# Five blocks of 250 user rows in place of 250, 500 and 500, with a new order on every engine

## The chip, the cores and the metric

The kernel runs as one program on all 8 cores of one Trainium2 chip. Each core does the same work on its own 1250 of the 10000 rows; no core waits for another. The time is that of the slowest core, in device microseconds (us). Inside a core, TensorE (PE), VectorE (DVE), ScalarE (ACT), GpSimd (POOL) and the queue that starts transfers (SyncE, SP) each run their own list of instructions strictly in order, and meet at semaphores.

## The reference

For 10000 users and 10000 items with 128 features:

```python
h = item_feat @ W_item.T + b_item
b = layernorm(x) @ W_user.T + b_user
x = x + relu(adj @ h + b)                       # adj is 10000 x 10000
l = layernorm(x)
logits = l @ Wg + bg + bias                     # 8 experts
top2 -> softmax over the two -> combine[t, e]
hid = relu(einsum('td,edh->teh', l, W1) + b1)   # 8 experts x 256
out = x + einsum('ted,te->td', einsum('teh,ehd->ted', hid, W2) + b2, combine)
```

The adjacency is 400 MB in all, 50 MB a core. All of it is computed to fp32 accuracy: each operand is split into a rounded part (`_hi`) and the rest (`_lo`), and one product is three matmuls, hi*hi, lo*hi and hi*lo.

## The kernel before, in words

**Blocks.** A core's 1250 users are cut into blocks, which are the columns of every matmul: `WIDTHS = (250, 500, 500)`. Block by block the kernel (1) sums `adj @ h` over 79 tiles of 128 items into one PSUM bank, one product (three matmuls) a tile; (2) adds the user part, takes the norm, and finds the two experts and their weights; (3) runs the feed-forward part in 16 chunks of 128 hidden rows, each with one product of the first layer (`hid`), a weighing by DVE, a split, and one product of the second layer (`y`, or the bank of `acc` that is free in the last block). So there are 79 adjacency products and 32 feed-forward products a block, each as wide as the block.

**The adjacency's way.** A chunk is 128 x 1000 numbers, 500 KB: 4 tiles at 250 users, 2 tiles at 500. SP loads it into `raw` (6 places), ACT makes `adj_hi` (5 places), DVE or, for the chunks in `ADJ_LOW_BY_POOL`, POOL makes `adj_lo` (4 places), and PE uses both. A place is free again when the chunk before it there is used up. There are 100 chunks, before and after.

**h.** The item features come in 20 groups (256 KB each), PE makes four tiles of `h` from each, DVE adds the bias (L841), ACT and DVE split it (L658, L852). This goes on beside the adjacency products of block 0, which need `h` tile by tile. The feed-forward weights come in 8 pieces of 256 KB. The small first transfers are `start` (128 KB), the rows of x for block 0 (125 KB) and the constants (206 KB, with two of 16 KB behind them).

**What happens between blocks.** After the last tile of a block: `x1T` (DVE, L985), its transposes into `turn_a` (PE), the statistics (DVE), the root (POOL, L766), the norm, the transposes into `turn_b`, the gate (L545), the choice of experts on DVE (L906 to L937), the transposes of the weights into `turn_b` (L504), and their spread over 128 rows (L567). Only then can a hidden chunk of that block be weighed.

**What sets the order.** Tables of numbers. Each engine walks through slots `s = -PRE ... SLOTS-1` and issues at each slot whatever carries that number: `ADJ_AT` is the slot of each adjacency tile, `LAYER1[b][k]`, `WEIGH[b][k]`, `SPLIT_HI`, `SPLIT_LO`, `LAYER2` those of a chunk's steps, `LOAD_ITEM`, `LOAD_ADJ`, `W_LOAD` those of the transfers. A slot is not a time: it only says what stands ahead of what on each engine. `HIGH_BY_VECTOR` and `LOW_BY_VECTOR` list the chunks whose splits DVE makes; ACT makes the other high parts and POOL the other low parts.

Of the kernel before, what the change touches and what calls it, by code (L numbers as in the profile page):

```python
# [28 lines left out]
WIDTHS = (250, 500, 500)  # L29
# [8 lines left out]
TILES = -(-N // P)  # L38
# [9 lines left out]
ADJ_LOW_BY_POOL = (6, 16, 17, 30, 54)  # L48
# [24 lines left out]
PRE = 24  # L73
LOAD_ITEM = [-24, -24, -23, -23, -23, -21, -21, -21, -21, -21, -21, -9, 13, 24, 27, 27, 32, 50, 50, 57]
LOAD_ADJ = [-24, -24, -24, -24, -18, -18, -17, -16, -16, -16, -1, 14, 17, 17, 40, 44, 44, 48, 64, 65, 65, 65,
    65, 65, 78, 79, 81, 81, 81, 81, 88, 88, 97, 97, 97, 97, 97, 99, 99, 99, 104, 119, 121, 126, 127, 127, 128,
    129, 129, 136, 137, 137, 141, 141, 141, 141, 141, 141, 142, 142, 142, 142, 142, 142, 142, 146, 146, 146,
    146, 146, 146, 146, 149, 149, 149, 150, 153, 159, 163, 184, 184, 186, 186, 186, 186, 186, 200, 200, 201,
    201, 204, 207, 207, 212, 213, 213, 227, 229, 232, 247]
LOAD_X_FIRST = -24  # L80
LOAD_SMALLS = -24
H_MADE = [-24, -24, -24, -12, -11, 2, 2, 2, 17, 21, 23, 23, 23, 32, 37, 39, 48, 52, 56, 57]
H_FULL = [-24, -21, -21, -13, -6, -4, 2, 4, 5, 12, 15, 22, 30, 42, 42, 43, 50, 56, 56, 57]
H_HIGH = [-14, -14, -11, -7, -7, -7, 4, 5, 5, 5, 10, 21, 25, 35, 40, 48, 69, 69, 69, 74]
H_LOW = [-18, -15, -10, -10, -3, 10, 11, 11, 12, 12, 20, 35, 43, 52, 54, 56, 56, 56, 66, 71]
HI_AT = [-24, -23, -19, -9, -2, 0, 2, 11, 11, 11, 13, 15, 18, 28, 45, 45, 45, 50, 52, 69, 73, 73, 74, 74, 75,
    75, 75, 78, 78, 81, 84, 97, 97, 103, 105, 105, 106, 106, 107, 110, 114, 118, 118, 119, 123, 125, 125, 126,
    126, 127, 134, 134, 138, 138, 144, 144, 144, 144, 144, 151, 161, 161, 161, 161, 162, 167, 167, 167, 170,
    171, 171, 175, 176, 176, 176, 184, 184, 184, 184, 184, 186, 190, 193, 200, 200, 200, 200, 203, 203, 206,
    206, 209, 209, 212, 212, 219, 225, 225, 225, 232]  # L90
LO_AT = [-24, -23, -3, -3, -3, -3, -3, 15, 15, 15, 28, 29, 48, 49, 49, 49, 56, 56, 64, 68, 70, 73, 75, 75, 79,
    81, 82, 84, 89, 89, 93, 93, 96, 96, 96, 96, 101, 102, 111, 112, 118, 118, 118, 118, 118, 120, 120, 126,
    128, 128, 136, 139, 140, 140, 146, 147, 147, 147, 147, 153, 153, 153, 155, 159, 167, 167, 169, 169, 172,
    175, 176, 176, 176, 181, 183, 184, 185, 185, 188, 192, 193, 193, 193, 193, 193, 193, 209, 210, 215, 219,
    219, 224, 224, 224, 224, 225, 225, 231, 231, 231]
ADJ_AT = list(range(ADJ_SLOTS))

ONE, TWO, TAIL_SLOT = TILES, 2 * TILES, 3 * TILES
SMALLS = -23
SMALLS_LOW = -16  # L100
X_STATS_FIRST = -24
LOAD_X = [None, 67, 136]
LOAD_XT = [54, 131, 213]
X_BIAS = [55, 161, 232]
X_STATS = [None, 75, 139]
X_ROOT = [None, 87, 140]
X_SHIFT = [12, 108, 144]
X_NORM = [14, 121, 153]
TURN_X = [28, 123, 157]
XLN_LO = [34, 135, 162]  # L110
USER = [71, 157, 164]
X1 = [73, 167, 245]
TURN_X1 = [79, 169, 241]
X1_SHIFT = [81, 174, 248]
X1_NORM = [79, 174, 296]
TURN_LN = [89, 179, 257]
LN_LO = [92, 183, 265]
GATE = [93, 188, 261]
ROUTE_TOP = [95, 190, 266]
ROUTE_EXP = [105, 189, 262]  # L120
TURN_C = [110, 197, 276]
SPREAD = [112, 199, 282]
RESULT = [218, 283, 429]
STORE = [233, 255, 376]
X1_ROOT = [91, 189, 246]
# [1044 lines left out]
```

## Time and profile before

| | |
|---|---|
| time, median of 3 runs | 266.22 us (266.08 to 267.12) |
| the profiled execution's own time | 264.57 us |
| its span on the slowest core (core 2) | 262.8 us |
| spans of the 8 cores | 255.7 to 262.8 us |
| PE busy | 231.9 us, 88% |
| DVE busy | 210.3 us, 80% |
| ACT busy | 153.7 us, 58% |
| POOL busy | 83.0 us, 32% |
| HBM read | 59.49 MB, 229 GB/s over the span |

The span runs from the first to the last instruction of one core. Busy is the union of an engine's instructions. A matmul's row shows its whole way through the array, so matmuls overlap in the records: the pace of PE is the distance between two starts, not the length of one row. "Granted clock" (PEclk) is the share of full speed that TensorE was given in a stretch; its two levels are 1.2 and 2.4 GHz. In brackets stands an engine's idle time just before an instruction, and what ended it.

### The profile page before, as it was taken

To read this page: it belongs to the slowest core of one execution; us is meant where nothing else is said; L and a number is where in the kernel's file an instruction comes from. 1 tells how busy PE (TensorE), PEld (TensorE's weight loads), DVE (VectorE), ACT (ScalarE), POOL (GpSimd) and SP (SyncE) were. 2 spreads that over 40 slices of the span, in tenths; PEclk is the share of its full clock that TensorE was granted. 3 is DMA by queue.
4 is the path that set the end of the run, shared out by engine and by line. 5 is a ranking of instruction groups with operands and counts; after the bars stand their busy time and mean duration, and the time that the engine had idled before them with its cause. 6 is when DMAs were issued, how large, how long until landed. Compare 5 with 4: busy or idle time off the path is not lost.

```text
span 262.8 us, 3790 instructions; the slowest of 8 cores (255.7 to 262.8 us)
## 1 busy us (share of the span) xinstructions
PE 231.9 (88%) x1258; PEld 199.0 (76%) x1258; DVE 210.3 (80%) x374; ACT 153.7 (58%) x212; POOL 83.0 (32%) x59
## 2 busy tenths in 40 slices
PE   2449975399899897979999999999999999999994
PEld 2349975399887675758888888888888888887883
DVE  1458869349699639799988989999699997998882
ACT  1156548344785475579576875977496672326540
POOL 0100300302604071277016400221016424854882
PEclk9957999899999997999999999999999999999999
DMA  6999996997999998999999999999888930000001
GB/s 126 280 315 324 249 312 149 248 307 198 322 275 267 218 330 250 281 305 275 298 350 285 272 302 371 254 318 364 264 297 257 319 126 0 1 4 11 28 0 39
DMA packets 20305, 60.38 MB, mean 230 GB/s; under 512 B 2311, under 2 KB 4036, under 8 KB 20286
## 3 DMA queue, kind: packets, MB, share of 16 engines
q1 hardware_dynamic: 20286, 60.14, 74.6%
q8 instruction: 10, 0.16, 0.2%
q14 instruction: 9, 0.07, 0.1%
HBM read 59.49 MB, written 0.64 MB: 229 GB/s over the span
## 4 chain that ended last, share of the span: by engine, by line
PE 72%; DMA 11%; DVE 8%; issue 4%; SPq 3%; ACT 2%; DVEq 0%; ACTq 0%
PE acc L484 16%; PE acc L485 15%; PE acc L486 15%; DMA items<-itemT_dram 7%; PE hid L498 5%; DVE adj_lo L826 4%; DMA raw<-adjT_dram 4%; PE hid L484 3%; PE hid L485 3%; PE hid L486 3%; PE y L484 2%; PE y L485 2%; PE y L486 2%; PE y L498 2%; DVE hid L841 1%
## 5 line engine op out<-in xcount | busy, mean ns | idle before, releaser
L658 ACT ACTIVATE adj_hi<-raw 128x1000 fp32r<-128x1000 f32 (+1 forms) x115 | 109.8, 973 | 58.5 <-DMA raw<-adjT_dram 29.7
L826 DVE TENSOR_TENSOR adj_lo<-raw,adj_hi 128x1000 fp32r<-128x1000 f32 (+1 forms) x93 | 116.4, 1292 | 15.6 <-ACT adj_hi L658 14.2
L484 PE MATMUL acc<-adj_hi,h_hi 128*128 128x500 f32 (+1 forms) x234 | 86.4, 369 | 4.0 <-DVE adj_lo L826 2.9
L485 PE MATMUL acc<-adj_lo,h_hi 128*128 128x500 f32 (+1 forms) x234 | 83.2, 355 | 0.0
L486 PE MATMUL acc<-adj_hi,h_lo 128*128 128x500 f32 (+1 forms) x234 | 83.0, 355 | 0.0
L770 POOL TENSOR_TENSOR hid_lo<-hid_sb,hid_hi 128x500 fp32r<-128x500 f32 (+1 forms) x24 | 34.8, 1462 | 74.4 <-ACT hid_hi L658 71.3
L484 PEld LDWEIGHTS acc<-adj_hi,h_hi 128*128 128x128 f32 x234 | 45.2, 193 | 11.6 <-ACT adj_hi L658 4.3
L486 PEld LDWEIGHTS acc<-adj_hi,h_lo 128*128 128x128 f32 x234 | 44.8, 192 | 6.0
L485 PEld LDWEIGHTS acc<-adj_lo,h_hi 128*128 128x128 f32 x234 | 45.2, 193 | 4.3
L498 PE MATMUL hid<-x1T,items 128*128 128x128 f32 x120 | 20.9, 331 | 19.1 <-DMA items<-itemT_dram 18.8
L498 PEld LDWEIGHTS hid<-x1T,items 128*128 128x128 f32 x120 | 18.6, 237 | 20.4 <-issue 11.6
L787 POOL TENSOR_TENSOR adj_lo<-raw,adj_hi 128x1000 fp32r<-128x1000 f32 x5 | 12.0, 2402 | 41.9 <-PE acc L486 32.3
L658 ACT ACTIVATE hid_hi<-hid_sb 128x500 fp32r<-128x500 f32 (+1 forms) x30 | 15.1, 516 | 14.2 <-DVE hid_sb L952 8.1
L952 DVE SCALAR_TENSOR_TENSOR hid_sb<-hid,minus_b,wgt_sb 128x250 f32<-128x250 f32 (+1 forms) x32 | 18.3, 600 | 2.6 <-issue 1.6
L841 DVE TENSOR_TENSOR hid<-hid,x1T 128x512 f32<-128x512 f32 x15 | 10.4, 696 | 11.1 <-PE hid L498 11.1
L770 POOL TENSOR_TENSOR adj_lo<-raw,adj_hi 128x500 fp32r<-128x500 f32 x11 | 15.5, 1424 | 9.1 <-ACT adj_hi L658 9.0
L766 POOL TENSOR_TENSOR rstd<-var_eps,minus_half 128x4 f32<-128x4 f32 x6 | 7.8, 1307 | 24.1 <-DVE var_eps L871 23.9
L658 ACT ACTIVATE h_hi<-hid 128x512 fp32r<-128x512 f32 x15 | 8.7, 591 | 9.2 <-DVE hid L841 9.2
L775 POOL TENSOR_TENSOR w_lo<-x1T,w_hi 128x512 fp32r<-128x512 f32 x4 | 7.1, 1768 | 14.5 <-ACT w_hi L658 14.5
L484 PE MATMUL hid<-ln_hi,w_hi 128*128 128x250 f32 (+1 forms) x32 | 10.8, 338 | 0.0
L484 PE MATMUL y<-hid_hi,w_hi 128*128 128x250 f32 (+1 forms) x32 | 10.7, 335 | 0.0
L485 PE MATMUL y<-hid_lo,w_hi 128*128 128x250 f32 (+1 forms) x32 | 10.7, 335 | 0.0
(128 smaller groups left out, 277.5 us busy)
## 6 DMA issues: line engine op xcount, KB each, us to landing
raw<-adjT_dram SPq DMA_DIRECT2D x97, 500.0 KB, 6.3
items<-itemT_dram SPq DMA_DIRECT2D x19, 256.0 KB, 9.7
x1T<-w_dram SPq DMA_DIRECT2D x4, 256.0 KB, 7.5
xT_sb<-w_dram SPq DMA_DIRECT2D x4, 256.0 KB, 6.9
xT_sb<-xT_dram SPq DMA_DIRECT2D x2, 250.0 KB, 5.8
raw<-adjT_dram SPq DMA_DIRECT2D x2, 250.0 KB, 5.5
x_rows<-x_dram SPq DMA_DIRECT2D x2, 224.0 KB
raw<-adjT_dram SPq DMA_DIRECT2D x1, 375.0 KB, 6.8
```

What stands on the lines that cost most here:

```text
L484: pe.matmul(out, hi, m_hi, start=start, stop=False)
L485: pe.matmul(out, hi, m_lo, start=False, stop=False)
L486: return pe.matmul(out, lo, m_hi, start=False, stop=stop)
L498: mm = pe.matmul(h_sums[g % len(h_sums)][:, t * D:(t + 1) * D], items[:, g % ITEMS, t * P:(t + 1) * P], wiT, start=True, stop=True)
L658: return act.activation(out, in_, ACT.Copy)
L766: pool.tensor_tensor(rstd[:, i, :], var_eps[:, i, :], minus_half[:, :], ALU.pow).then_inc(rooted, 1)
L770: pool.tensor_tensor(place(lows, b, k), place(weighted, b, k), place(highs, b, k), ALU.subtract).then_inc(hid_lo_made, 1)
L775: pool.tensor_tensor((w1_lo, w2_lo)[i % 2][:, quarter(i // 2)], w_raw[i], (w1_hi, w2_hi)[i % 2][:, quarter(i // 2)], ALU.subtract).then_in ...
L787: last = pool.tensor_tensor(adj_lo[:, c % LO_RING, 0:n], raw[:, c % RING, 0:n], adj_hi[:, c % HI_RING, 0:n], ALU.subtract)
L826: last = dve.tensor_tensor(adj_lo[:, c % LO_RING, 0:n], raw[:, c % RING, 0:n], adj_hi[:, c % HI_RING, 0:n], ALU.subtract)
L841: dve.tensor_tensor(h, h, b_item.broadcast_to([P, n, D]), ALU.add).then_inc(h_full, 1)
L952: dve.scalar_tensor_tensor(out=place(weighted, b, k), in0=place(sums, b, k), scalar=minus_b[:, k:k + 1], in1=wgt_sb[:, b % 2, 0:w], op0=AL ...
```

## The change

The block widths become five times 250, so all adjacency and feed-forward products are 250 wide. The number of adjacency chunks stays 100, and each block's last chunk is 750 wide before the split of its final tile. Every order table is new, and counts two slots a tile of 250 users. `X_AFTER` is not used anywhere. Per-part buffers shrink with `Q`, the most 125-row parts that a block has, from 4 to 2. No function changes. The diff, cut to its core:

```diff
-WIDTHS = (250, 500, 500)
+WIDTHS = (250, 250, 250, 250, 250)
-ADJ_LOW_BY_POOL = (6, 16, 17, 30, 54)
+ADJ_LOW_BY_POOL = (13, 18, 68)
-PRE = 24
+PRE = 26
+X_AFTER = tuple(range(BLOCKS))
-LOAD_ITEM = [-24, -24, -23, -23, -23, -21, -21, -21, -21, -21, -21, -9, 13, 24, 27, 27, 32, 50, 50, 57]
+LOAD_ITEM = [-21, -20, -11, -7, -6, -3, -3, -3, -3, -3, -3, 19, 47, 49, 54, 54, 62, 104, 107, 115]
-ADJ_AT = list(range(ADJ_SLOTS))
+ADJ_AT = [2, 3, 4, 6, 8, 10, 12, 14, 16, 18, 20, 22, 24, 26, 28, 30, 32, 34, 36, 38, 40, 42, 44, 46, 48, 50,
...
-    [270, 272, 281, 285, 293, 300, 302, 303, 322, 329, 347, 371, 373, 373, 373, 374],
+    [878, 878, 879, 879, 888, 888, 888, 907, 907, 907, 915, 919, 921, 937, 937, 937],
...
-HIGH_BY_VECTOR = [(8, 15), (), (14,)]
-LOW_BY_VECTOR = [(4, 5, 8, 10, 11, 12), (14, 15), (3, 5, 7, 13, 14)]
-SLOTS = TAIL_SLOT + 193
+HIGH_BY_VECTOR = [(8, 11, 15), (1, 12, 15), (5, 10), (4,), (10,)]
+LOW_BY_VECTOR = [(), (15,), (13,), (0, 1, 3, 5, 9, 10), (4, 12, 13, 14)]
+SLOTS = 1040
```

The first place is the start of SP's list, the queue of transfers. `raw` is the adjacency, `items` the item features from which `h` is made. Before:

```order
L455 DMA x1T<-start_dram 128x256
L406 DMA items<-itemT_dram 128x512 x2
L423 DMA x_rows<-x_dram 112x256
L423 DMA x_rows<-x_dram 13x256
L415 DMA raw<-adjT_dram 128x1000 x4
L466 DMA cst<-consts_dram 128x411
L467 DMA x1T<-selector_dram 32x128
L468 DMA b_sum<-b_rows_dram 32x128
L406 DMA items<-itemT_dram 128x512 x9
```

After:

```order
L483 DMA x1T<-start_dram 128x256
L443 DMA raw<-adjT_dram 128x1000 x3
L434 DMA items<-itemT_dram 128x512 x3
L494 DMA cst<-consts_dram 128x411
L495 DMA x1T<-selector_dram 32x128
L496 DMA b_sum<-b_rows_dram 32x128
L434 DMA items<-itemT_dram 128x512 x2
L443 DMA raw<-adjT_dram 128x1000 x3
```

Three chunks of the adjacency now stand ahead of the first item group, and three more ahead of the sixth.

The second place is PE's list after the last adjacency tile of all, around the transposes of the last block's expert weights (`turn_b<-cst,comb_two`). `hid<-ln_hi` and `y<-hid_hi` are the layers of the block before the last, `hid<-adj_hi` and `acc<-adj_hi` those of the last block, whose parts lie in the adjacency's buffers. Before:

```order
L484 MATMUL hid<-adj_hi,w_hi 128x500
L485 MATMUL hid<-adj_lo,w_hi 128x500
L486 MATMUL hid<-adj_hi,w_lo 128x500
L484 MATMUL hid<-adj_hi,w_hi 128x500
L485 MATMUL hid<-adj_lo,w_hi 128x500
L486 MATMUL hid<-adj_hi,w_lo 128x500
L484 MATMUL y<-hid_hi,w_hi 128x500
L485 MATMUL y<-hid_lo,w_hi 128x500
L486 MATMUL y<-hid_hi,w_lo 128x500
L504 MATMUL turn_b<-cst,comb_two 32x125 x4
```

After:

```order
L512 MATMUL y<-hid_hi,w_hi 128x250
L513 MATMUL y<-hid_lo,w_hi 128x250
L514 MATMUL y<-hid_hi,w_lo 128x250
L532 MATMUL turn_b<-cst,comb_two 32x125 x2
L512 MATMUL y<-hid_hi,w_hi 128x250
L513 MATMUL y<-hid_lo,w_hi 128x250
L514 MATMUL y<-hid_hi,w_lo 128x250
L512 MATMUL y<-hid_hi,w_hi 128x250
L513 MATMUL y<-hid_lo,w_hi 128x250
L514 MATMUL y<-hid_hi,w_lo 128x250
L595 MATMUL turn_b<-combT,select 128x250
L512 MATMUL hid<-adj_hi,w_hi 128x250
```

Counted over the whole piece, from the last adjacency tile to the spread of the last block's weights: before, PE has 21 products there (18 of block 1, with two more of it behind the spread, and 3 first-layer products of block 2), in the order 2, then `x1T`'s transposes, 8, the norm's transposes, 4, the gate, 6, the weights' transposes, 1, the spread. After, it has 17, all of block 3: 1, 10, 2, 2, 2 in the same five gaps. No first-layer product of the last block stands ahead of the spread any more.

## Rows read from the trace of the kernel before

**Rows 1.** Busy time by stage (windows): us, instructions, granted clock, DMA share, GB/s.

```profile
0.00:9.00 9.00, 3.90 (x16) 3.56 (x16) 2.37 (x13) 1.28 (x1) 0.41 (x6) 1.00 0.72 161
9.00:17.00 8.00, 0.51 (x3) 0.29 (x2) 2.43 (x5) 2.21 (x4) 0.92 (x1) 0.72 0.96 299
...
38.00:50.00 12.00, 4.76 (x37) 4.38 (x37) 8.40 (x10) 8.86 (x14) 1.27 (x1) 1.00 0.78 188
...
78.00:98.00 20.00, 18.50 (x91) 14.76 (x91) 13.52 (x28) 12.23 (x16) 7.15 (x5) 1.00 0.95 275
98.00:120.00 22.00, 18.43 (x79) 13.90 (x80) 20.06 (x44) 14.41 (x22) 8.23 (x6) 0.92 0.92 279
120.00:221.00 101.00, 101.00 (x507) 85.94 (x506) 92.90 (x143) 70.77 (x94) 29.45 (x19) 1.00 0.86 278
```

**Rows 2.** PE timeline, starts of products at 250 and at 500 columns.

```profile
70.38 0.28 PE L484 MATMUL acc<-adj_hi,h_hi 128*128 128x250 f32 x1
...
77.05 0.28 PE L484 MATMUL acc<-adj_hi,h_hi 128*128 128x250 f32 x1
...
246.56 0.38 PE L484 MATMUL hid<-adj_hi,w_hi 128*128 128x500 f32 x1
...
258.62 0.38 PE L484 MATMUL acc<-adj_hi,w_hi 128*128 128x500 f32 x1
```

**Rows 3.** Timelines of PE and ACT, the start and the waits for items.

```profile
5.11 4.11 PE L498 MATMUL hid<-x1T,items 128*128 128x128 f32 x16 [5.11 <-DMA items<-itemT_dram]
16.71 2.08 PE L498 MATMUL hid<-x1T,items 128*128 128x128 f32 x8 [7.49 <-DMA items<-itemT_dram]
...
50.10 2.05 PE L498 MATMUL hid<-x1T,items 128*128 128x128 f32 x8 [5.12 <-DMA items<-itemT_dram]
...
54.42 1.05 PE L498 MATMUL hid<-x1T,items 128*128 128x128 f32 x8
...
15.82 0.31 ACT L658 ACTIVATE select<-x1T 32x128 fp32r<-32x128 f32 x1 [4.99 <-DMA x1T<-selector_dram]
```

**Rows 4.** Groups by shape, of DVE and of POOL: count, busy us, mean ns, idle before.

```profile
L826 DVE TENSOR_TENSOR adj_lo<-raw,adj_hi 128x1000 fp32r<-128x1000 f32 x92 | 115.7, 1299 | 15.6 <-ACT adj_hi L658 14.2 <-PE acc L486 1.2
L952 DVE SCALAR_TENSOR_TENSOR hid_sb<-hid,minus_b,wgt_sb 128x500 f32<-128x500 f32 x16 | 11.2, 730 | 0.0
L952 DVE SCALAR_TENSOR_TENSOR hid_sb<-hid,minus_b,wgt_sb 128x250 f32<-128x250 f32 x16 | 7.1, 469 | 2.6 <-issue 1.6 <-PE hid L486 1.0
L770 POOL TENSOR_TENSOR hid_lo<-hid_sb,hid_hi 128x250 fp32r<-128x250 f32 x10 | 13.1, 1320 | 42.1 <-ACT hid_hi L658 39.0 <-DVE hid_hi L960 3.0
```

**Rows 5.** Timelines of POOL and DVE: low parts beside each other and alone.

```profile
93.63 2.36 POOL L787 TENSOR_TENSOR adj_lo<-raw,adj_hi 128x1000 fp32r<-128x1000 f32 x1 [8.95 <-ACT adj_hi L658]
...
133.46 0.73 POOL L770 TENSOR_TENSOR hid_lo<-hid_sb,hid_hi 128x250 fp32r<-128x250 f32 x1 [8.48 <-ACT hid_hi L658]
...
88.65 1.20 DVE L826 TENSOR_TENSOR adj_lo<-raw,adj_hi 128x1000 fp32r<-128x1000 f32 x1 [0.33 <-PE acc L486]
...
96.19 2.12 DVE L826 TENSOR_TENSOR adj_lo<-raw,adj_hi 128x1000 fp32r<-128x1000 f32 x1 [6.00 <-ACT adj_hi L658]
```

**Rows 6.** Timelines after the last adjacency tile, of PE, DVE and POOL.

```profile
220.74 0.38 PE L526 MATMUL acc<-adj_hi,h_hi 128*128 128x500 f32 x1
222.30 0.60 PE L504 MATMUL turn_a<-cst,x1T 128*125 128x128 f32 x4
236.25 0.59 PE L504 MATMUL turn_b<-cst,comb_two 125*32 125x125 f32 x4
...
221.16 0.74 DVE L985 SCALAR_TENSOR_TENSOR x1T<-acc,minus_b,xT_sb 128x500 f32<-128x500 f32 x1 [1.22 <-PE acc L526]
232.26 0.19 DVE L906 TENSOR_TENSOR logits<-turn_a,gate_bias 125x32 f32<-125x32 f32 x1
259.48 0.74 DVE L972 TENSOR_TENSOR x1T<-acc,x1T 128x250 f32<-128x250 f32 x2 [2.61 <-PE acc L486]
...
225.19 1.01 POOL L766 TENSOR_TENSOR rstd<-var_eps,minus_half 128x4 f32<-128x4 f32 x1
```

## What I predict, and how

> **What bounds the kernel now.** I read the table of busy time by stage first. In the 101 us from 120 to 221 PE is busy 101.0 us, at full clock, while DVE is busy 92.9 and the DMA share is 0.86 [rows 1]. Nothing makes PE wait there. After 221 the transfers are over and PE runs on with gaps of no size until its last product [rows 2, 6]. The time that PE loses lies ahead of 120 us: 5.1 us idle in the first stretch, 7.5 in the second, 7.2 in 38 to 50, 1.5 in 78 to 98 and 3.6 in 98 to 120, 24.9 in all [rows 1]. The timeline says for what: item groups, three times, that stand in the queue behind other transfers [rows 3]. After such a gap PE also runs slowly: 8 item matmuls start over 2.08 and 2.05 us at 16.7 and 50.1, where they take 1.05 at 54.4, and the granted clock of that stretch is 0.72 [rows 1, 3]. I put this at some 7 us over the four gaps (2.3 + 2.6 + 1.3 + 1.0). So 32 us are lost before 120, and from there the kernel's time is PE's work.
>
> So the questions are: does narrower work cost PE more, how much of the 32 us comes back, and is the end of the last block covered as well as before.
>
> **PE's work.** At 250 columns 19 products start within 6.67 us, 0.351 us each; at 500 columns 18 within 12.06 us, 0.670 each [rows 2]. Two of the first cost 0.032 us more than one of the second. The change turns 156 adjacency products, 64 of the feed-forward part and 2 user products from 500 to 2 x 250: 222 x 0.032 = 7.1 us. Two more sets of transposes, gate, spread and bias for the same number of parts: each change of kind adds about 0.1 us, a dozen more of them, 1.2 us. Sum: +8.3 us of PE, with certainty in the sign.
>
> The Trainium skill weighs this otherwise. "TensorE: Matmul & The Clock Gate", section "Back-to-back issue gap", has N/2.4 + 2.5 ns for the warm gap, so halving a matmul costs only 2.5 ns: an estimate of 666 x 2.5 ns = 1.7 us in place of 7.1. The trace disagrees (117 ns at 250, 223 ns at 500), so the sum goes by the rows.
>
> **Where the last adjacency tile now stands.** Before, it starts at 220.74 [rows 6], with 32 feed-forward products of block 0 and 12 of block 1 done. After, 96 of blocks 0 to 2 and 15 of block 3 stand ahead of it (front's count: 17 follow). Adjacency: 390 x 0.351 - (78 x 0.351 + 156 x 0.670) = +5.0. Feed-forward: 111 x 0.351 - (32 x 0.351 + 12 x 0.670) = +19.7. Others +1.2. So 246.6 if as much is lost ahead of it as before.
>
> **The end.** Before, 42.1 us lie between that start and the span's end, all filled. After, the last block has a chain of its own, at half the width. From the tile's start: x1 begins at 0.4 (221.16 against 220.74), takes 0.5; transposes to 1.4; statistics with two parts, some 1.1; root 1.0 plus its release (POOL, 1.01 at 225.19) to 3.7; shift and two rows of the norm, with weighings of block 3 queued between on DVE, to 4.9; PE is then just through its 11 products (3.9 us). Norm's transposes, copy, gate to 6.3. From the gate's end to finished expert weights DVE needed 232.26 to 236.25 (where their transposes start) with four parts, 4.0 us [rows 6]; with two parts 4 short instructions fewer, 3.4. So weights' transposes at 9.7, but PE has only 2 products (0.7 us) between gate and them: 2.7 us idle. Before, 6 products of 0.67 stood there. Two more products and the spread, to 10.9. Then 32 products, 11.2 us, plus one or two small waits for the first weighing, 1 us; then the same close as before: 258.62 + 0.67 to 262.8 is 3.5 us. In all 26.7, against 42.1.
>
> The low parts of the last block are the unknown there. POOL makes 12 of 16. A 250-wide one took 0.73 us alone and 1.32 in the mean [rows 4, 5]: 8.8 to 15.8 us beside PE's 11.2. DVE has only 16 weighings there (7.5 us), so I take the near end, 0.8 to 0.9, which PE's products hide. At the mean the end comes 4 to 5 us later.
>
> Sum without any change at the start: 246.6 + 26.7 = 273.3, or 10.5 us over the span of before. This is what the first 120 us must give back.
>
> **The start.** Transfers land about in order. Before, start + 2 item groups (0.64 MB) land at 5.1 us, and all up to the selector (some 3.0 MB) at 15.8 [rows 3]: 4.5 us per MB. Now three chunks stand ahead of the first items: 0.13 + 1.5 + 0.26 MB, so the first item matmul at about 10.8, not 5.1. But the next groups follow at once, and the first four tiles can run behind them. The sixth group stands behind another 1.5 MB; 4.85 MB at the 299 GB/s of the second stretch [rows 1] is 22 us, and PE has by then 5 groups and 4 tiles (8 us with the slow clock): one gap of 3. At 22 us the new order is 1.5 us ahead of the old. The 7.2 us in 38 to 50 came from items 13 to 16 (the wait before 50.1 [rows 3]), which stand in SP's list behind a chunk whose place waits for a low part by POOL; now no chunk under 13 is POOL's, and the four groups are asked for sooner, though still behind 1.5 MB. I expect a gap of 2 to 3, and less slow clock: 4 us back. From 78 to 120 the feed-forward products of block 0 start after 19 tiles of 0.35 instead of 15 to 18 of 0.67, which helps PE when the adjacency is late: 2 us back of the 5.1. Together 7.5. The bounds: 0 (DVE, below, takes it all), and 16 (only the unavoidable start and half of the rest stay).
>
> **DVE.** 80 weighings x 0.469 = 37.5 against 16 x 0.469 + 32 x 0.730 = 30.9: +6.6 [rows 4]. Five expert choices at 3.4 against three at 4.0: +5. Chunks at the blocks' ends +2, splits about 0, small operations +2. So 210 becomes about 226, at an unchanged 92 full chunks. Without h that is 39 us a block beside PE's 42: 0.94, where the stretch from 120 has 0.92 [rows 1]. It is tight, not over. POOL's low parts are 68 where they were 35, though half as wide. Beside one of them a chunk took 2.12 us instead of 1.20 [rows 5], so they are paid by DVE. I add 2 us of PE waits in the middle.
>
> The Trainium skill has this too: the "GPSIMD Engine Reference", "Key points", says that GpSimd shares its SBUF interfaces with VectorE, with contention for instructions with two SBUF inputs. By that rule the trace agrees, and the third case below is its result.
>
> **Forecast.** 262.8 + 10.5 - 7.5 + 2 = 267.8 or so, 5 us over the span of before, with its own range of 263.5 to 272. The profiled execution took 264.57, 1.8 over its span, and the median of the runs is 266.22. Moved onto the median: 271.3 us, slower by 1.9%.
>
> **The rivals.**
> 1. Faster, because the early losses go. For it: 32 us are lost before 120, and the narrow blocks bring other work for PE 6 us sooner. If only 16 of the 32 stay, the span is 273.3 - 16 + 1 = 258.3, and the time 261.7. It decides from 10.5 + waits in the middle, so from 12 us regained of 32. Against it: the first items land 5.7 us later, and DVE, which must add the bias to the first `h` before anything else can go on, starts as much later with the same work for block 0.
> 2. DVE and POOL bind the middle. For it: 0.94 is near 1, and a POOL part beside every second DVE instruction stretches both. If the mean of the 92 chunks rises from 1.30 to 1.40 (9 us) and PE waits for 8 of it, the time is 271.3 + 6 to 8 = 278.
> 3. The end: POOL's low parts at 1.32 us each bind the last block, PE's products wait for 4.6 us: 276.
> 4. The order hides nothing new, and the transfers bind as before: the start gives back nothing, 271.3 + 5 = 276 to 279, counted with the second.
>
> **How the numbers follow.** My forecast 0.50, the first rival 0.24, the second with the fourth 0.18, the third 0.08. About 0.5% (1.3 us) is what can be told from no change. Faster by more than that: most of the first rival, 0.21. Within it: its rest and the low flank of mine, 0.10. Slower: 0.69. The range leaves out the last tenth on each side: 262 to 279.
>
> **What would show it.** Right: 250-wide products 0.35 us apart all through; the last adjacency tile at 239 to 243; 25 to 28 us from there to the end; an idle PE of 2 to 3 us ahead of the last weights' transposes; the first item matmul near 11 us; DVE busy near 226. Wrong: PE waits for `adj_lo` that add up to over 5 us between 120 and the last tile (second rival), waits of the last `y` products for POOL (third), or a total PE idle before 120 under 14 us (first).

## The result, and the profile after

The changed kernel takes 271.74 us in the median of 4 runs (270.14 to 273.3), the kernel before 266.67 in the same comparison (266.08 to 267.58): a ratio of 1.0187, with a 95% interval of 1.0115 to 1.0258. The profiled execution took 273.3 us, its slowest core (core 0) 271.4. It is the longest of its four, and that of before (264.57) was shorter than all runs beside it; the two spans differ by 8.6 us where the medians differ by 5.1. So a single pair of traces overstates the change. Below I use the medians over the 8 cores too; they come from the same two executions, so they overstate it as well, though by less.

First the stages, core 0 of the changed kernel; the columns are those of [rows 1].

```profile
0.00:9.00 9.00, 0.00 (x0) 0.00 (x0) 1.22 (x6) 1.28 (x1) 0.30 (x5) 1.00 0.73 177
9.00:17.00 8.00, 5.38 (x32) 5.21 (x32) 2.31 (x4) 1.66 (x3) 0.00 (x0) 1.00 1.01 308
...
38.00:50.00 12.00, 7.66 (x52) 7.05 (x51) 8.10 (x16) 5.29 (x9) 4.12 (x3) 0.82 0.84 280
78.00:98.00 20.00, 16.79 (x138) 15.74 (x137) 15.08 (x39) 11.79 (x18) 4.54 (x6) 1.00 0.92 249
98.00:120.00 22.00, 20.06 (x156) 19.24 (x155) 18.02 (x26) 14.86 (x25) 13.37 (x12) 0.92 0.86 246
120.00:244.00 124.00, 123.37 (x1050) 122.79 (x1050) 114.64 (x242) 80.43 (x130) 52.52 (x48) 1.00 0.76 237
```

PE does nothing for 9 us and then catches up. Of the 7.2 us that were idle from 38 to 50, 4.3 are left. From 78 to 120, 5.2 us are idle on this core, as many as before. From 120 to the last adjacency tile PE has 0.63 us without work, beside a DVE busy for 0.92 of the time.

Then PE's timeline, core 0.

```profile
11.57 4.48 PE L526 MATMUL hid<-x1T,items 128*128 128x128 f32 x24 [11.57 <-DMA items<-itemT_dram]
...
46.26 2.05 PE L526 MATMUL hid<-x1T,items 128*128 128x128 f32 x8 [4.34 <-DMA items<-itemT_dram]
...
88.12 1.06 PE L609 MATMUL y<-xT_sb,wgt_sb 128*32 128x128 f32 x8 [0.92 <-DMA xT_sb<-w_dram]
...
106.43 1.39 PE L609 MATMUL y<-xT_sb,wgt_sb 128*32 128x128 f32 x8 [1.94 <-DMA xT_sb<-w_dram]
...
244.19 0.28 PE L554 MATMUL acc<-adj_hi,h_hi 128*128 128x250 f32 x1
...
254.14 0.60 PE L532 MATMUL turn_b<-cst,comb_two 125*32 125x125 f32 x2 [2.78 <-DVE comb_two L965]
...
255.81 0.41 PE L595 MATMUL turn_b<-combT,select 128*128 128x250 f32 x1
...
264.04 0.28 PE L512 MATMUL acc<-adj_hi,w_hi 128*128 128x250 f32 x1
...
265.79 0.28 PE L512 MATMUL acc<-adj_hi,w_hi 128*128 128x250 f32 x1
```

The wait for items that answers the 5.12 of [rows 3] is 4.34 long; it is for group 12 (counted from 0), where before it was for group 13. New are waits of the weight folds for their pieces (L609). The last adjacency tile starts at 244.19, against 220.74 [rows 6]; from it to the end are 27.2 us, against 42.1, and in them PE stands still for 2.78 us ahead of the weights' transposes. That wait is 2.78 or 2.79 on all 8 cores. What comes behind it is not the same on all. On cores 2 and 6 the clock stays at its upper level and the end is 25.93 us long; on the other six it falls during the wait or within 1.3 us behind it, and the end is 27.2 to 28.5 us long. Two stretches of 5 us behind the wait, of core 2 and of core 1 (columns of [rows 1]):

```profile
246.00:251.00 5.00, 5.00 (x44) 5.00 (x43) 3.52 (x10) 3.33 (x9) 2.38 (x4) 1.00 0.07 26
249.00:254.00 5.00, 4.92 (x24) 4.87 (x25) 2.18 (x7) 1.94 (x5) 1.16 (x2) 0.50 0.00 0
```

PE has 24 matmuls in core 1's, at the lower level, and 44 in core 2's. On core 0, from 264.04, 5 products of the last block start within 1.75 us, 0.350 each.

The groups that answer [rows 4] (columns as there), DVE and POOL:

```profile
L854 DVE TENSOR_TENSOR adj_lo<-raw,adj_hi 128x1000 fp32r<-128x1000 f32 x92 | 113.5, 1260 | 7.5 <-ACT adj_hi L686 3.9 <-PE acc L514 3.4
L980 DVE SCALAR_TENSOR_TENSOR hid_sb<-hid,minus_b,wgt_sb 128x250 f32<-128x250 f32 x64 | 27.9, 470 | 6.1 <-ACT wgt_sb L686 3.8 <-issue 1.7 <-POOL hid_lo L798 0.2
L798 POOL TENSOR_TENSOR hid_lo<-hid_sb,hid_hi 128x250 fp32r<-128x250 f32 x56 | 57.9, 1048 | 48.9 <-ACT hid_hi L686 36.9 <-DVE hid_hi L988 11.7
L798 POOL TENSOR_TENSOR adj_lo<-raw,adj_hi 128x250 fp32r<-128x250 f32 x12 | 8.9, 774 | 6.6 <-ACT adj_hi L686 6.5
```

DVE's chunks became shorter, 1.26 us for 1.30, and the 12 low parts of the last block by POOL take 0.77 each. DVE is busy for 222.3 us in all, POOL for 95.9.

**The medians of the 8 cores**, in us, from the profiled executions. "Slow" is the time by which the clock was short, the length of a window times what its granted clock lacks to 1, worked out core by core and averaged; it is the most that PE can have lost by it. (The profiled executions of e3 and of the repeat fell into a slower state, which comes with any kernel now and then, and are left out.)

| kernel | last adjacency tile | from it to the end | PE idle before 120 | slow, 0 to 78 | slow, 78 to 120 | slow, from 210 |
|---|---|---|---|---|---|---|
| before | 218.0 | 42.0 | 25.7 | 3.6 | 0.2 | 0.3 |
| after | 239.7 | 27.3 | 21.8 | 2.9 | 1.8 | 1.8 |
| e1 (before, matmuls in halves) | 221.5 | 42.3 | 25.8 | 4.7 | 0.6 | 0.1 |
| e6 (before, narrow matmuls) | 222.7 | 42.8 | 27.1 | 3.8 | 0.0 | 0.1 |
| e2 (after, four products moved) | 238.3 | 27.2 | 20.4 | 2.9 | 1.8 | 0.9 |
| e7 (after, items 12 to 15) | 237.4 | 26.6 | 20.8 | 2.2 | 1.2 | 1.1 |
| e8 (after, both item moves) | 237.2 | 27.5 | 18.4 | 2.6 | 1.0 | 2.2 |
| e4 (after, weight pieces) | 240.1 | 27.4 | 21.8 | 2.8 | 3.0 | 2.2 |
| e10 (after, root earlier) | 240.2 | 27.5 | 20.5 | 3.4 | 2.8 | 2.4 |
| e11 (e10 and e8 together) | 238.1 | 27.8 | 18.6 | 3.5 | 1.7 | 2.3 |
| e5 (before, items 13 to 15) | 214.9 | 42.3 | 24.3 | 4.0 | 0.2 | 0.2 |
| e9 (e5 again) | 213.9 | 42.1 | 23.0 | 3.2 | 0.0 | 0.1 |

e5 and e9 are the same kernel: two executions of one kernel can lie 1 us apart in the first and the third column, and smaller differences there say little.

The sum for the change: the tile comes 21.7 us later; idle time fell by 3.9 before 120 and rose by 0.3 behind it (0.6 for 0.3); the clock was short for 0.9 us more up to 210. That leaves 24.4 us of PE work moved or added ahead of the tile (up to 25.3 if the slow clock cost less than its most), and 14.7 saved behind it. In all +7.0. The spans of the other runs give +5 to +7 for a median core.

Over the whole span, in the means of the 8 cores: it is 7.5 us longer. Idle time is the same, 29.1 us for 29.4, because the gap at the end took what the start gave back. The clock was short for 6.5 us, where it had been 4.1. So at least 5.4 us of the 7.5 are additional work of PE, and up to 2.4 are the slow clock.

### The profile page after: what moved, and what is told of

Its sections match the earlier page's. It is cut to its first block, busy times and chain, and to the rows that moved or that the text cites. A ratio compares the mean times of both kernels' runs of the same rounds, so it can differ in the third digit from the quotient of the medians.

```text
span 271.4 us, 5378 instructions; the slowest of 8 cores (261.8 to 271.4 us)
## 1 busy us (share of the span) xinstructions
PE 239.3 (88%) x1930; PEld 233.7 (86%) x1930; DVE 222.3 (82%) x460; ACT 157.2 (58%) x253; POOL 95.9 (35%) x94
## 4 chain that ended last, share of the span: by engine, by line
PE 64%; DMA 18%; DVE 8%; POOL 3%; issue 2%; ACT 1%; SPq 1%; DVEq 0%; ACTq 0%
PE acc L512 14%; PE acc L513 13%; PE acc L514 13%; DMA items<-itemT_dram 8%; DMA xT_sb<-w_dram 8%; PE hid L526 5%; DVE adj_lo L854 4%; PE hid L512 3%; PE hid L513 3%; PE hid L514 3%; PE y L512 3%; PE y L514 2%; PE y L513 2%; DMA raw<-adjT_dram 2%; POOL adj_lo L798 1%
## 5 line engine op out<-in xcount | busy, mean ns | idle before, releaser
L512 PE MATMUL acc<-adj_hi,h_hi 128*128 128x250 f32 x390 | 113.7, 291 | 2.4 <-DVE adj_lo L854 2.3
L513 PE MATMUL acc<-adj_lo,h_hi 128*128 128x250 f32 x390 | 110.0, 282 | 0.0
L514 PE MATMUL acc<-adj_hi,h_lo 128*128 128x250 f32 x390 | 109.9, 282 | 0.0
L512 PEld LDWEIGHTS acc<-adj_hi,h_hi 128*128 128x128 f32 x390 | 75.0, 192 | 4.1 <-issue 3.5
L513 PEld LDWEIGHTS acc<-adj_lo,h_hi 128*128 128x128 f32 x390 | 75.3, 193 | 0.0
L798 POOL TENSOR_TENSOR hid_lo<-hid_sb,hid_hi 128x250 fp32r<-128x250 f32 x56 | 57.9, 1048 | 48.9 <-ACT hid_hi L686 36.9
L514 PEld LDWEIGHTS acc<-adj_hi,h_lo 128*128 128x128 f32 x390 | 74.9, 192 | 0.0
L686 ACT ACTIVATE hid_hi<-hid_sb 128x250 fp32r<-128x250 f32 x55 | 21.6, 408 | 24.8 <-PE y L514 14.7
L980 DVE SCALAR_TENSOR_TENSOR hid_sb<-hid,minus_b,wgt_sb 128x250 f32<-128x250 f32 x64 | 27.9, 470 | 6.1 <-ACT wgt_sb L686 3.8
L512 PE MATMUL y<-hid_hi,w_hi 128*128 128x250 f32 x64 | 18.7, 292 | 0.2 <-POOL hid_lo L798 0.2
```

The costliest lines, as they stand in the source:

```text
L512: pe.matmul(out, hi, m_hi, start=start, stop=False)
L513: pe.matmul(out, hi, m_lo, start=False, stop=False)
L514: return pe.matmul(out, lo, m_hi, start=False, stop=stop)
L686: return act.activation(out, in_, ACT.Copy)
L798: pool.tensor_tensor(place(lows, b, k), place(weighted, b, k), place(highs, b, k), ALU.subtract).then_inc(hid_lo_made, 1)
L980: dve.scalar_tensor_tensor(out=place(weighted, b, k), in0=place(sums, b, k), scalar=minus_b[:, k:k + 1], in1=wgt_sb[:, b % 2, 0:w], op0=AL ...
```

## The experiments

**The change again.** Nothing is edited.

> The changed kernel itself, timed again beside the kernel before and the three others on one chip, so that they can be compared. Expected 1.019 of before, 271 to 272 us. The last adjacency tile on the slowest core between 240 and 245 us, PE idle ahead of the last block's weights' transposes 2.8 us, PE idle ahead of 120 us some 25 us.

Measured: 270.02 us against 265.71, ratio 1.0155 (1.0115 to 1.0195). By the two measurements the change is slower by 1.5 to 1.9%, with intervals that reach from 1.1 to 2.6%.

**e1 and e6, the width by itself.** Both take the kernel before and issue 632 of its 666 wide matmuls (all but 34 that open a bank) in halves of 250 columns. e1 puts the halves of a matmul side by side, with the same weights; e6 does all three matmuls on one half first, then on the other, as blocks of 250 do. Order and buffers stay. The core of e1, with `parts` the two halves:

```diff
+                for p in parts:
+                    pe.matmul(out[:, p], hi, m_lo[:, p], start=False, stop=False)
+                for p in parts:
+                    mm = pe.matmul(out[:, p], lo, m_hi[:, p], start=False, stop=stop and p is parts[-1])
```

and of e6:

```diff
+                for p in parts:
+                    if not start:
+                        pe.matmul(out[:, p], hi, m_hi[:, p], start=False, stop=False)
+                    pe.matmul(out[:, p], hi, m_lo[:, p], start=False, stop=False)
+                    mm = pe.matmul(out[:, p], lo, m_hi[:, p], start=False, stop=stop and p is parts[-1])
```

> The kernel before with its order untouched, but each 500-wide matmul of a product issued as two of 250 columns (all but the ones that start a sum: 632 of 666). It pays for the narrow matmuls and nothing else. My theory: a 250-wide matmul takes 117 ns of PE and a 500-wide one 223, so 632 x 10.7 ns = 6.7 us more, 273 us, ratio 1.025; a little less where PE has slack before 120 us. Rival, from the section Back-to-back issue gap in the Trainium skill: 632 x 2.5 ns = 1.6 us, 268 us, ratio 1.006. If it comes out under 1.01, the price of the change is in the end and the middle, not in the width.

> The kernel before, its order untouched, with the same 632 of 666 wide matmuls split into halves as in the run that split each matmul by itself (that one took 0.9% more, its products 0.680 us apart), but now half a product after the other: hi*hi, hi*lo, lo*hi on the first 250 columns, then on the second, which is the sequence of weights that the changed kernel has. If the sequence of weights sets the price of a narrow matmul, the products lie 0.70 us apart and the time is 6 to 7 us over before (ratio 1.024). If the changed kernel's 0.351 a product has another cause, they lie 0.68 apart again and the ratio is 1.009 as there.

PE's timeline of e1, core 1, the first matmul of two products and the fifth behind it:

```profile
251.68 0.39 PE L488 MATMUL acc<-adj_hi,w_hi 128*128 128x250 f32 x2
...
255.08 0.39 PE L488 MATMUL acc<-adj_hi,w_hi 128*128 128x250 f32 x2
```

and of e6, core 3, where a product has two of these rows:

```profile
250.78 0.28 PE L490 MATMUL acc<-adj_hi,w_hi 128*128 128x250 f32 x1
...
251.14 0.28 PE L490 MATMUL acc<-adj_hi,w_hi 128*128 128x250 f32 x1
...
252.87 0.38 PE L487 MATMUL hid<-adj_hi,w_hi 128*128 128x500 f32 x1
```

5 products in 3.40 us are 0.680 each in e1; 3 products in 2.09 are 0.697 in e6; whole ones took 0.670 [rows 2], two of the changed kernel 0.70. The times: e1 267.74 us, 1.0092 (1.0056 to 1.0128), +2.4; e6 269.6, 1.0135 (1.0085 to 1.0184), +3.6. Both kernels load weights 1890 times, so the number of loads doesn't tell them apart. Of the 0.032 us that a product pays for its width, 0.010 go to the additional matmuls and 0.017 more to the change of weights at every one of them. The Trainium skill, "TensorE: Matmul & The Clock Gate", section "Back-to-back issue gap", has 2.5 ns beside the columns' own time for a single matmul: e1 shows 10 ns for 3 more matmuls, 3.3 each, near it, e6 27 for 3, 9 each. Here the rule comes near only where the weights stay.

Both times miss my expectations. e1 was expected at 1.025, with its products as dear as the changed kernel's; they were not. For e6 the pace came as expected, and with it 6 to 7 us; only 3.6 us came (2.3 to 4.9), and by the table 4.7 ahead of the tile and 0.8 behind it, of which 1.4 are idle time. Why the pace of the last products is not paid in full over the whole kernel stays open.

**e2, the gap of 2.78 us.** Four first-layer products of the last block are moved ahead of the weights' transposes, and the high and low parts of its norm with them.

```diff
-LN_LO = [168, 364, 512, 679, 848]
-LN_HI = [161, 349, 517, 678, 860]
-    [878, 878, 879, 879, 888, 888, 888, 907, 907, 907, 915, 919, 921, 937, 937, 937],
+LN_LO = [168, 364, 512, 679, 817]
+LN_HI = [161, 349, 517, 678, 814]
+    [833, 833, 833, 833, 888, 888, 888, 907, 907, 907, 915, 919, 921, 937, 937, 937],
```

> The changed kernel, with four first-layer products of the last block moved ahead of the transposes of its expert weights, and the norm's high and low parts made ahead of the expert choice, so that PE has 1.4 us more to do in the 2.8 us gap of the end. If the gap costs what it lasts, it shrinks to 1.4 us plus 0.7 us by which the choice starts later: gain 0.5 to 1.4 us. If it also costs the clock (the products behind it are 0.21 instead of 0.12 us apart on seven of eight cores in the changed kernel's profile for some 3 us), a shorter gap gives 2 to 3 us. Rival: the end is bound by POOL's low parts, and filling the gap gives nothing.

Measured: 270.34 us, 1.0164 (1.0119 to 1.021): no gain. PE's timeline, core 2:

```profile
249.45 0.39 PE L512 MATMUL y<-hid_hi,w_hi 128*128 128x250 f32 x1 [0.94 <-POOL hid_lo L798]
...
253.03 0.39 PE L532 MATMUL turn_b<-cst,comb_two 125*32 125x125 f32 x2 [0.86 <-DVE comb_two L965]
...
255.31 0.38 PE L512 MATMUL hid<-adj_hi,w_hi 128*128 128x250 f32 x1 [1.05 <-DVE raw L980]
```

One wait of 2.78 became three, 2.85 together. The products that were moved are missing behind the spread, where the fifth now waits until a bank is weighed. The end is 27.2 us long in the median of the cores, for 27.3, but this is two effects that cancel. On the cores whose clock stayed up the end is 26.9 to 27.0 us long (four cores), where it was 25.93 (two cores): the transposes of the weights come 10.8 to 11.2 us behind the tile, for 9.95, so the chain of the norm and the experts got longer. In return the clock fell on four cores in place of six, and was short for 1.7 us on each of them, where it had been 1.7 on four cores and 3.4 on two. In the changed kernel 1.7 us of slow clock go with an end 1.3 to 1.5 us longer, 3.4 us with one 2.5 to 2.6 us longer. (The expectation counts the fall on seven cores; the record of the clock has it on six.) So where the clock falls, the gap of 2.78 us costs more than it lasts; splitting it won some of this back and lost it to the longer chain.

**e3, e7 and e8, the early item groups.** All on the changed kernel: e3 asks for the first two groups ahead of the three chunks, e7 for groups 12 to 15 (counted from 0) right behind group 11, e8 for both.

The diff is that of e8; e3 has its first two numbers alone, e7 the four 20 alone.

```diff
-LOAD_ITEM = [-21, -20, -11, -7, -6, -3, -3, -3, -3, -3, -3, 19, 47, 49, 54, 54, 62, 104, 107, 115]
+LOAD_ITEM = [-26, -26, -11, -7, -6, -3, -3, -3, -3, -3, -3, 19, 20, 20, 20, 20, 62, 104, 107, 115]
```

> The changed kernel, with the first two item groups asked for ahead of the first three adjacency chunks, as before the change. If the late first item (11.6 us) costs time, the first item matmuls start near 5 us, and up to 3 us come back at the end: 269 us. If the third and following groups set the pace anyway, as in the kernel before, PE waits 6 us there instead, and the time stays within 1 us of the changed kernel's.

> The changed kernel, with the item groups 12 to 15 asked for ahead of chunks 10 to 12. The wait for items ahead of 46 us (4.3 us, and slow clock behind it) should go, block 0 end 3 to 4 us earlier. If nothing later takes it back, 267 us, ratio 1.003. Rival: the folds wait for the weight pieces, whose chain starts at the end of block 0 and moves with it, so nothing is taken back there, but DVE is then the next limit: gain of 1 us or less, ratio 1.012 and more.

> After, with both changes of item loads together: the first two item groups ahead of the three chunks, and groups 13 to 16 right behind group 12 instead of 28 to 35 slots later. Alone, each took the median last adjacency tile of the 8 cores from 239.7 (239.1 in the second profiled run of after) to 237.8 and 237.4. If idle PE before 120 us simply adds up, both together should bring some 3.5 us over after: last tile (median of cores) near 235.5, the time near 267 to 268, ratio to before 1.005 to 1.008. If the first 78 us are bound by DVE's work for h and the low parts, as PE's waits for adj_lo and h_lo in the second of these kernels suggest (1.98, 1.02, 0.43 and 1.97 us), the two gains are one and the same: last tile again at 237 to 238, time 269 to 270, ratio 1.012 to 1.016. In both cases the 27 us from the last tile to the end stay.

Measured: e3 270.12 us, 1.0151 (1.0105 to 1.0198); e7 269.34, 1.0143 (1.009 to 1.0196); e8 269.03, 1.0165 (1.0135 to 1.0196). None is clear of the changed kernel's 1.0155 to 1.0187; in e3 and e7 too it was the rival that came, not the gain. PE's waits in e8, core 2:

```profile
5.00 3.75 PE L526 MATMUL hid<-x1T,items 128*128 128x128 f32 x16 [5.00 <-DMA items<-itemT_dram]
14.10 2.08 PE L526 MATMUL hid<-x1T,items 128*128 128x128 f32 x8 [5.34 <-DMA items<-itemT_dram]
19.35 0.55 PE L512 MATMUL acc<-adj_hi,h_hi 128*128 128x250 f32 x1 [1.47 <-DVE adj_lo L854]
25.98 1.16 PE L526 MATMUL hid<-x1T,items 128*128 128x128 f32 x8 [1.03 <-DVE h_lo L880]
```

The first items come 7 us sooner than on the same core of the changed kernel, and the next wait for items is 5.34 us long: what is asked for first lands first, and the rest as much later. After 19 us PE waits for DVE. e8 took 3.4 us of idle time out of the first 120 (18.4 for 21.8), and the tile comes 2.5 us sooner, yet the time is within the measurement of the changed kernel's. So the early item loads hold at most a little of what is lost; e8's second theory, that the two gains are one, fits better than the sum.

**e4, the weight pieces.** On core 0 of the changed kernel the folds wait 0.92, 0.78 and 1.94 us for pieces 3, 5 and 7, which come one after another through one buffer. e4 loads these three ahead of their time into places of the item features that are free by then. The waits that guard these places change with it, on SP and, not in the cut below, on POOL, whose low part of block 0's hidden chunk 1 then waits until all pieces are folded and split.

```diff
-W_LOAD = [7, 12, 142, 202, 202, 210, 216, 220]
+W_LOAD = [7, 12, 142, 160, 202, 175, 216, 190]
+        for i in (3, 5, 7):
+            w_raw[i] = items[:, 8 + i // 2, :]
```

> The changed kernel, with the feed-forward weight pieces 3, 5 and 7 loaded into three of the item places that are free by then, earlier, instead of one after the other into the place of xT. In the changed kernel each of the last three folds waits for its piece (0.9, 0.8 and 1.9 us, the last with slow clock behind it), because piece 5 can only be asked for when piece 3 is used up. If that chain is where the earlier end of block 0 is lost again, PE idle between 78 and 120 falls from 5.1 us to about 1.5 and the time by 3 to 5 us, to 266 to 268. Rival: the adjacency, which these pieces now compete with for transfers, arrives later instead, and the time stays within 1 us of the changed kernel's.

Measured: 272.83 us, 1.0247 (1.0193 to 1.0301): no gain, and rather slower than the changed kernel, which neither theory had. The waits for pieces are gone, but one ahead of them grew. PE's timeline of e4, core 2:

```profile
80.14 0.40 PE L531 MATMUL turn_b<-cst,rows 125*128 125x125 f32 x2 [4.22 <-ACT rows L710]
```

Over the 8 cores e4 waits 1.03 to 4.22 us there (mean 2.7), the changed kernel 1.03 to 2.48 (mean 1.5). The clock was short for 3.0 us from 78 to 120, for 1.8. And core 0 was the exception: on the seven others PE's idle time from 78 to 120 was 0 to 2.2 us in the changed kernel to begin with (2.8 to 6.1 before, over the 8 cores).

**e10 and e11, the gap at 76 us and the clock.** After block 0's last tile POOL makes the root behind a low part of a weight piece. DVE, ACT, POOL and PE of the changed kernel, core 3:

```profile
76.62 0.16 DVE L906 SCALAR_TENSOR_TENSOR shift<-moments,rstd 125x2 f32<-125x2 f32 x1 [1.86 <-POOL rstd L794]
...
77.38 0.79 ACT L711 ACTIVATE rows<-turn_a,shift,rstd 125x128 f32<-125x128 f32 x2
...
74.65 1.29 POOL L803 TENSOR_TENSOR w_lo<-x1T,w_hi 128x512 fp32r<-128x512 f32 x1 [7.85 <-ACT w_hi L686]
75.90 0.69 POOL L794 TENSOR_TENSOR rstd<-var_eps,minus_half 128x2 f32<-128x2 f32 x1
...
78.32 0.45 PE L532 MATMUL turn_b<-cst,rows 125*128 125x125 f32 x2 [2.48 <-ACT rows L711]
```

Behind this wait the same core's clock is at its lower level for much of a stretch full of work:

```profile
78.00:87.00 9.00, 8.21 (x44) 7.96 (x45) 6.80 (x18) 4.74 (x8) 0.00 (x0) 0.62 0.90 183
```

e10 puts the root ahead of that low part, and one `adj_hi` behind the rows; e11 adds the item loads of e8.

```diff
-    136, 139, 139, 175, 181, 181,
+    136, 139, 150, 175, 181, 181,
-W_LOW = [-2, 34, 156, 226, 257, 265, 269, 270]
+W_LOW = [-2, 34, 184, 226, 257, 265, 269, 270]
```

> After, with one change for the norm of block 0: POOL makes the root ahead of a low part of a weight piece (1.28 us) that stood before it, and ACT makes the normed rows ahead of one adj_hi (1.04 us). In the trace of after this is where PE waits 1.03 to 2.48 us near 76 us, and on 6 of 8 cores a slow clock costs 1.3 to 3.4 us between 78 and 120 us (mean 1.8; before 0.2). If the slow clock there is the answer to that gap, the wait falls to some 0.5 us, the slow clock of that stretch to under 0.7 us in the mean of the cores, and the last adjacency tile comes 1.5 to 2.5 us sooner: ratio near 1.007 to 1.010, 267 to 268 us. If the clock falls for the whole stretch of small transposes, gate and folds and not for this gap, the wait alone goes (1 us at most): ratio 1.012 to 1.016.

> The same, with the item groups 0 and 1 and 13 to 16 asked for sooner as well, that is every change of the start that was tried on after. If PE's idle time and slow clock ahead of 120 us are what is left to gain, last adjacency tile at 234 to 235 in the median of the cores, ratio 1.000 to 1.006, 265 to 267 us: the bounds of what the start can give back. If DVE binds the first 78 us, it is no better than the kernel with the root alone. Neither theory lets it fall under the kernel before, since its PE work ahead of the end is 24 us more and its end only 15 us shorter.

Measured: e10 271.38 us, 1.025 (1.0207 to 1.0293); e11 270.62, 1.0186 (1.0142 to 1.0231). e10 is slower than either theory had it. e11 has none of the gain of its first theory; it fits the second, that it is no better than e10, from which its interval doesn't part it. The same engines in e10, core 0:

```profile
75.54 1.21 DVE L906 SCALAR_TENSOR_TENSOR shift<-moments,rstd 125x2 f32<-125x2 f32 x1 [0.81 <-POOL rstd L794]
...
76.79 0.81 ACT L711 ACTIVATE rows<-turn_a,shift,rstd 125x128 f32<-125x128 f32 x2 [3.08 <-DVE shift L906]
...
74.82 0.69 POOL L794 TENSOR_TENSOR rstd<-var_eps,minus_half 128x2 f32<-128x2 f32 x1 [8.01 <-DVE var_eps L899]
75.47 1.26 POOL L803 TENSOR_TENSOR w_lo<-x1T,w_hi 128x512 fp32r<-128x512 f32 x1
...
77.74 0.41 PE L532 MATMUL turn_b<-cst,rows 125*128 125x125 f32 x2 [1.93 <-ACT rows L711]
```

The root is out 1.1 us sooner, but POOL then starts the low part, and the `shift` on DVE, 0.16 us long before, takes 1.21: it ends at 76.75, 0.02 after POOL's instruction. The Trainium skill has this in "SBUF — State Buffer", section "SBUF: two separate sides": the pair of ports that DVE and GpSimd share is locked for a whole instruction, and a DVE instruction with two SBUF inputs waits until it is free. By that rule the trace agrees. So the wait at 76 did not shrink; it became 1.92 or 1.93 us on all 8 cores, where it had been 1.03 to 2.48 with a mean of 1.5.

What the clock does behind this wait can be read from every kernel of the table. Here "short" is counted from 3 us ahead of the transposes to 10 us behind them, in the mean of the cores:

| kernel | wait, mean | wait, cores | short, mean | cores without a fall |
|---|---|---|---|---|
| e2 | 1.0 | 1.03 to 1.04 | 1.5 | 1 |
| e8 | 1.1 | 1.02 to 1.28 | 1.3 | 2 |
| e7 | 1.2 | 1.04 to 2.31 | 1.5 | 1 |
| after | 1.5 | 1.03 to 2.48 | 1.7 | 3 |
| e10 | 1.9 | 1.92 to 1.93 | 3.0 | 0 |
| e11 | 2.0 | 1.92 to 2.17 | 2.1 | 1 |
| e4 | 2.7 | 1.03 to 4.22 | 3.2 | 0 |
| before | 1.4 | 1.16 to 1.62 | 0.0 | 8 |

Among the kernels with blocks of 250 a longer wait goes with more slow clock, as expected in kind, but loosely: e10 and e11 have the same wait and differ by 0.9 us. And the wait at its shortest, near 1.03 us, still leaves 1.3 to 1.5 us (e8, e2). So its length is not all: before, the clock fell behind it on no core, at 1.16 to 1.62 us. One difference is that in the changed kernel a second wait follows, here on core 1, 0.9 us behind the transposes:

```profile
78.88 0.60 PE L573 MATMUL turn_a<-cst,cols 128*125 128x8 f32 x4 [0.47 <-ACT cols L686]
```

Before, products of the adjacency stand there. No run tried whether that is the reason.

**e5, the same queue mended in the kernel before.** There the item groups 13 to 15 (counted from 0) stand in SP's list behind three chunks, whose loads SP needs 9.45 us to start. SP's queue before, core 2, in the second row groups 13 to 16:

```profile
31.54 9.45 SPq L415 DMA_DIRECT2D raw<-adjT_dram  x3
...
41.51 3.37 SPq L406 DMA_DIRECT2D items<-itemT_dram  x4
```

e5 asks for groups 13 to 15 sooner, and changes nothing else.

```diff
-LOAD_ITEM = [-24, -24, -23, -23, -23, -21, -21, -21, -21, -21, -21, -9, 13, 24, 27, 27, 32, 50, 50, 57]
+LOAD_ITEM = [-24, -24, -23, -23, -23, -21, -21, -21, -21, -21, -21, -9, 13, 13, 14, 14, 32, 50, 50, 57]
```

> The kernel before, with the item groups 13 to 16 asked for ahead of adjacency chunks 11 to 13 and not behind them. Nothing else. If the 5.1 us wait for items ahead of 50 us costs what it lasts, PE idle in 38 to 50 falls from 7.2 us to under 3 and the time from 266 to 262 or 263, ratio 0.985. Rival: DVE or the chunks that come later take it back: ratio 0.995 to 1.0.

> Before with item groups 14 to 16 (and 13) asked for 10 to 13 slots sooner, the same kernel as the one that measured 0.9819 [0.9767, 0.9871] with only 4 undisturbed runs. If the gain is the wait of 5.1 us ahead of 50 us, it comes again: ratio 0.980 to 0.985, 261 to 262 us, PE's idle time from 22 to 78 us 3 us less than before in the median of the cores, and the last tile some 3 us sooner. If it was the luck of a few runs, the ratio lies above 0.99.

Measured: 261.66 us, 0.9819 (0.9767 to 0.9871), and again (as e9) 261.31 us, 0.9869 (0.9835 to 0.9902). The queue, here with groups 12 to 15, and the stage of 38 to 50 us in e5, core 6:

```profile
29.86 3.36 SPq L406 DMA_DIRECT2D items<-itemT_dram  x4
```

```profile
38.00:50.00 12.00, 9.56 (x81) 9.38 (x82) 9.79 (x13) 9.37 (x15) 1.66 (x2) 1.00 0.97 289
```

As expected, three loads, groups 13 to 15, leave 10 to 11 us sooner, PE is busy 9.56 us in that stage where it was 4.76 [rows 1], and the last tile comes at 214.9 in the median of the cores, for 218.0. This version beats both kernels, with blocks of 250, 500 and 500.

## Why the prediction came out as it did

The forecast was 271.3 us, the median 271.74. The sign was right, and so were the two large terms, the work moved ahead of the tile and the shorter end. What the start gives back came to less than half, and errors in the other terms offset most of that.

**PE's work: right in size, a little too large.** The pace of narrow products is 0.350, as predicted. The sum had 7.1 us at 0.032 a product for the width, the 34 openings included that the experiments left whole. 222 x 0.027 = 6.0 is what the pace in e6 gives; in time the width alone cost 3.6 us there, and 2.4 in e1 with weights that stay. The shift of the last adjacency tile without any gain was set at 25.9 us and measures 24.4 to 25.3.

**The end: right, with two errors that offset.** 26.7 us were predicted, 27.2 are there on the slowest core and 27.3 in the median, 14.7 less than before for the predicted 15.4. The 2.7 us of idle PE is 2.78, the transposes of the weights stand 9.95 us behind the tile for 9.7, and the low parts take 0.77 us, the near end of their bounds. The sum did not have the slow clock behind the gap. Where the clock stayed up, the spread comes at 10.9 us as predicted and the end is 25.93 us long, 0.8 less than predicted; on core 0 the spread comes at 11.6, and the slow clock makes the end 1.3 us longer. The choice of the near end was the important one: at 1.32 us the end would have been 4 to 5 us longer. PE waits for one of POOL's parts for 0.20 us.

**The start: the term of 7.5 us is the step that failed.** Idle time before 120 fell by 3.9 us in the median of the cores, and the clock was short for 0.9 us more: 3.0 us came back, less than half. The first item matmul starts at 11.57, for some 10.8. On 38 to 50 the wait is 4.34 us where I expected 2 to 3. SP's queue of the changed kernel, core 0, the second row groups 12 to 15:

```profile
27.74 4.15 SPq L443 DMA_DIRECT2D raw<-adjT_dram  x3
31.94 5.06 SPq L434 DMA_DIRECT2D items<-itemT_dram  x4
```

I had expected groups 13 to 16 to be asked for sooner. Groups 13 to 15 are, by 6 to 8 us; but group 12, which left at 31.07 before, leaves at 31.94 behind the same three chunks, and it is the one for which PE now waits until 46.26. e7 and e8, which ask for it sooner, bring the last tile another 2.3 to 2.5 us forward. On 78 to 120 I expected 2 us back. The idle time did go (0 to 2.2 us on seven cores, 5.2 on core 0 with the folds' waits), and what it gave was lost again in the slow clock of that stretch, 1.8 us for 0.2. I had counted gaps by their length and put the clock down only to those of the first 50 us. In the means of the cores, the first 78 us gave back 1.7 us of the 5.5 expected, and 78 to 120 gave 1.0 of 2.

**The middle: 2 us of waits were expected, 0.3 came.** DVE was busy 222.3 us, not 226, and its chunks took 1.26 us, not more than 1.30. POOL's 56 low parts did not stretch them; it was they that took 1.05 us, where one alone took 0.73 [rows 5]. The prediction had the price on DVE by a wrong reading: the chunk of 2.12 us starts at 96.19, when the low part of 2.36 beside it in [rows 5] is over. What ran there was another one, POOL, core 2, before:

```profile
95.94 1.32 POOL L775 TENSOR_TENSOR w_lo<-xT_sb,w_hi 128x512 fp32r<-128x512 f32 x1
```

It ends at 97.26, and the chunk 1.05 us later, as if it had waited for that end.

So the error of the start made the change 4.5 us dearer than forecast, and the end 0.7; the work made it 1.5 cheaper and the middle 1.7: +7.0 in the medians of the cores, for the predicted 5.0. That the time then lay within 0.5 us is luck, not precision.

**The rivals.** The first needed idle time under 14 us before 120; it is 21.8, and 18.4 in the kernel with both item moves. Its threshold, 12 us regained of 32, was not near with any experiment on the changed kernel. The second needed over 5 us of waits for `adj_lo` behind 120, and the third the mean of POOL's parts at the end; neither is there: PE is idle for 0.6 to 1.8 us in all from 120 to the tile, and POOL's parts at the end took 0.77. Of the fourth, the transfers do bind the start, but 3.0 us came back.

What stays open: why the clock falls behind the wait at 76 us in the changed kernel and not in that of before, with waits of like length. The time was no better where the wait grew (e4, e10, e11), and shortening it to 1.03 us on all cores (e2) took only 0.2 us off the slow clock there. And the cause of the whole is shown in part: 3.6 us of some 5 by the width alone (e6); the rest, the slow clock and the new order, was read from traces and not taken away by a run.

## What to carry to other kernels

Here blocks of half the width paid twice: at each matmul, above all where each has its own weights, and by a last block whose chain has less other work beside it, with a gap that brought the slow clock on most cores. What they gave back is a shorter end. Before such a change is made, read the queue of transfers for a load that stands behind one without a free place: here three loads moved up were worth 3 to 5 us, as much as or more than the 3.0 us that the new order won back at the start. And where a short instruction of DVE lies on the path, see what POOL starts just before it.

## What the runs showed of the hardware

- Two matmuls of 250 columns with the same weights take 10 ns a product (three pairs) more than whole ones, with weights that change each time 27 ns, at the same number of weight loads.
- A DVE instruction of 0.16 us took 1.21 us beside a POOL instruction of 1.26 and ended 0.02 us after it. To give POOL's short instruction precedence only moved the wait to DVE.
- After a gap of 2.78 us in the last block, the same on all cores, the clock was short for 1.7 or 3.4 us on 6 of 8, and the end was 1.3 to 2.6 us longer there than on the two where it stayed up.
- After waits of 1.9 us at 76 us the clock was short for 1.7 to 3.4 us on every core in one kernel (e10) and on 7 of 8 in another (e11); after waits of 1.2 to 1.6 us at that place in the kernel before, on none.
